# Windowed attention: who makes the two transposed copies of a strip's third step

### Which function is being tuned?

```python
xw = _window_partition(h)                      # 49 tokens a window
qkv = (xw @ qkv_w.T + qkv_b)                   # q, k, v: heads of 8 channels
attn = jnp.einsum('bhnd,bhmd->bhnm', q * SCALE, k) + rpb + mask
attn = jax.nn.softmax(attn, axis=-1)
o = jnp.einsum('bhnm,bhmd->bhnd', attn, v)     # then projection and residual
y = _layernorm(x); x = x + gelu(y @ w1.T + b1) @ w2.T + b2
```

### Which lines change?

The two copies of the third step (the halves of the probabilities that were computed three steps before) are no longer made by ScalarE around its second pair of GELUs. VectorE makes them with `tensor_copy`: the first between the third maximum and the block-diagonal product for the fourth step, the second between that product and the third sum. The copies of the other three steps stay on ScalarE. Waits and counts are the same.

```diff
@@ ScalarE
-                keep(2, 0)
                 if back:
                     gelu(1)
-                keep(2, 1)
-                if back:
                     act.preload_act_table_set(LN_EXP)
                 exp(2)
@@ VectorE
+                def keep(k, i):
+                    m = n + k - AV_LAG
+                    if exists(t, r + (k - AV_LAG) // STEPS):
+                        dve.wait_ge(transposed, 2 * m + i + 1)
+                        if i == 0 and (not isinstance(m, int) or m > 1):
+                            dve.wait_ge(attended, m - 1)
+                        V.tensor_copy(pt[(k - AV_LAG) % 2][i][:].rearrange("p j (a c) -> p (j a) c", a=2)[:, :, 0:WT],
+                                      T[:].rearrange("p (x c) -> p x c", c=64)[:, :, 0:WT]).then_inc(pt_kept, 1)
+
@@ VectorE
                 add(2)
                 peak(2)
+                keep(2, 0)
                 if exists(t, r):
                     blockdiag(3)
+                keep(2, 1)
                 total(2)
```

### Where does the old version spend its time?

How to read it: one execution, slowest core, us unless ns; L and a number is a source line. 1 busy time by engine, 2 the same in 40 slices (tenths; PEclk the granted TensorE clock), 3 DMA queues, 4 the chain that set the end, 5 groups by cost and what they waited for, 6 DMA issues and landing times.

```text
span 8623.3 us, 307873 instructions
## 1 busy us (share of the span) xinstructions
PE 7287.9 (85%) x109729; PEld 4576.7 (53%) x109729; DVE 6231.3 (72%) x30668; ACT 5139.2 (60%) x15592; POOL 2741.9 (32%) x3800
## 2 busy tenths in 40 slices
PE   7888888788888844677777777777999999999998
PEld 4555555455555521455554555545666666666665
DVE  6777777677777755666666666666888888888886
ACT  6777777677777754444444444444666666666664
POOL 4555555455555500000000000001444444444443
PEclk9999999899999966555555555555888888888887
DMA  0000000000000034100000000000111111111110
GB/s 22 12 12 12 12 12 12 16 19 20 21 19 21 19 96 135 31 11 11 11 11 10 11 10 11 11 11 19 30 29 30 30 30 30 30 30 30 29 29 25
DMA packets 610241, 208.48 MB, mean 24 GB/s; under 512 B 426976, under 2 KB 609424, under 8 KB 609696
## 3 DMA queue, kind: packets, MB, share of 16 engines
q1 hardware_dynamic: 609824, 202.09, 9.4%
HBM read 98.30 MB, written 103.55 MB: 23 GB/s over the span
## 4 chain that ended last, share of the span: by engine, by line
PE 46%; DVE 7%; ACT 4%; issue 2%; DMA 0%; POOL 0%; SPq 0%; DVEq 0%; POOLq 0%; ACTq 0%
PE g_G L1075 33%; DVE g_N L1384 5%; PE m_U L1145 5%; ACT g_rz L1253 4%; PE m_Y L1145 4%; PE m_A L1145 4%; DVE g_zh L1390 2%; PE m_B L1182 0%; PE m_B L1214 0%; DVE m_hm L1488 0%; DVE g_zh L1393 0%; DVE g_zh L1391 0%; ACT m_hg L1316 0%; PE m_B L1145 0%; DMA g_ident<-consts 0%
## 5 line engine op out<-in xcount | busy, mean ns | idle before, releaser
L1075 PE MATMUL g_G<-g_zh,g_wz 128*128 128x16 f16 (+1 forms) x28503 | 1607.9, 180 | 630.7 <-DVE g_zh L1390 613.2
L1075 PEld LDWEIGHTS g_G<-g_zh,g_wz 128*128 128x128 f16 x28503 | 1220.5, 104 | 1456.6 <-DVE g_zh L1390 1269.8
L1253 ACT ACTIVATE g_rz<-g_G 128x32 f32<-128x32 f32 x3168 | 634.0, 200 | 2263.8 <-PE g_G L1075 2261.3
L1075 PE MATMUL g_G<-g_zn,g_wh 128*128 128x16 f16 (+1 forms) x28503 | 1587.4, 178 | 0.0
L1384 DVE TENSOR_TENSOR_SCAN g_N<-g_rz,g_G 128x32 f32<-128x32 f32 x3168 | 724.8, 229 | 1069.0 <-ACT g_rz L1253 985.2
L1075 PEld LDWEIGHTS g_G<-g_zn,g_wh 128*128 128x128 f16 x28503 | 1174.9, 102 | 167.6
L484 POOL TENSOR_TENSOR s<-s,mx 128x784 f32<-128x784 f32 x512 | 866.5, 1692 | 945.2 <-DVE mx L568 916.6
L1255 ACT ACTIVATE g_omz<-g_rz,g_half_s 128x16 f32<-128x16 f32 x3168 | 974.8, 308 | 102.9
L1558 POOL TENSOR_TENSOR m_dif<-m_fw,m_rv 128x256 f32<-128x256 f32 x99 | 72.1, 728 | 3030.2 <-DVE g_h L1401 3030.2
L491 POOL TENSOR_TENSOR pn<-ex,rc 128x784 f32<-128x784 f32 x512 | 771.8, 1507 | 468.2 <-DVE rc L576 468.2
L1075 PE MATMUL g_G<-g_x,g_wi 128*128 128x128 f16 x3564 | 817.3, 301 | 0.0
(11 more groups left out here) (234 smaller groups left out, 13483.6 us busy)
## 6 DMA issues: line engine op xcount, KB each, us to landing
hist<-g_h SPq DMA_DIRECT2D x396, 64.0 KB, 2.0
m_res<-resid SPq DMA_DIRECT2D x198, 64.0 KB, 1.9
m_rv<-hist SPq DMA_DIRECT2D x396, 32.0 KB, 2.1
m_fw<-hist SPq DMA_DIRECT2D x396, 32.0 KB, 2.0
out<-m_y SPq DMA_DIRECT2D x198, 64.0 KB, 1.6
tok<-xo SPq DMA_DIRECT2D x64, 196.0 KB, 2.0
b_x<-tok SPq DMA_DIRECT2D x56, 224.0 KB, 3.1
resid<-b_res SPq DMA_DIRECT2D x56, 224.0 KB, 2.0
```

The costliest lines, as they stand in the source:

```text
L1075: return nc.tensor.matmul(dst, a, b, start=start, stop=True, skip_group_check=True)
L1253: A(rz[:, :, :, 1], RZ[u][:, :, j, :], ACT.Tanh, scale=0.5 * unscale).then_inc(rz_ready, 1)
```

### What were the times without the change?

| what | value |
|---|---|
| time, median of 3 runs | 8626.75 us (8620.35 to 8627.91) |
| profiled execution, its own time / span | 8625.18 us / 8623.3 us |
| busy in 0 to 1540 us (first layer) | PE 1350.96, DVE 1159.93, ACT 1178.68, POOL 800.96 us |
| granted TensorE clock, 0 to 1540 us / 1540 to 3080 us | 1.00 / 0.98 of full speed |
| copy of T, L412, ACT, 128x392 | x1024, mean 504 ns |
| subtraction, L484, POOL, 128x784 | x512, mean 1692 ns |
| one strip, first layer | 23.8 us: its third-step gh starts at 1007.00 and at 1030.81 |
| one strip, second layer | 22.4 us: a table load of L418 starts at 2399.91 and at 2422.36 |
| idle of DVE ahead of L574 (sum), 400 to 1400 us | 130.9 us, all ended by ACT L404 (42 strips) |
| idle of DVE ahead of L574 (sum), 1800 to 2800 us | 155.2 us, all ended by ACT L404 |

### What happened to the run time?

Run time went down by 0.96%.

| | before | after |
|---|---|---|
| time, median of 4 runs each | 8624.6 us (8620.35 to 8627.91) | 8544.76 us (8543.19 to 8548.07) |
| ratio, 95% interval | | 0.9904 [0.9891, 0.9917] |
| span of the profiled execution | 8623.3 us | 8541.3 us |
| one strip, first layer | 23.82 us | 23.21 us |
| one strip, second layer | 22.45 us | 21.71 us |

The last such update of the second layer starts at 3057.69 us before and at 2978.74 us after: 79 of the 82 us between the two spans are there by the end of the attention. The strips alone would make 64 x 0.61 + 64 x 0.74 = 86 us.

The account below looks back on a forecast made before the run. The prediction took each strip to be bound by a chain through ScalarE, VectorE and TensorE, with no engine full. 0.73 us less about 0.1 was put at 0.65 us; 128 strips give 83 us, forecast 8545 us, range 8518 to 8600.

Parts of the forecast that it names:

- The first copy: ScalarE, step three: removing it buys nothing, since the second pair of GELUs already waits 0.23 us for TensorE.
- The second copy and its wait: ScalarE, before the table load: removing both moves load, exponentials and sum forward by 0.73 us a strip.
- room for its new work: VectorE, before the third sum: two copies of about 0.55 us each fit inside 3.12 us of idle time.
- VectorE's copy: Each of the two copies on VectorE takes about 0.55 us, by its PSUM read of the same size.
- The block-diagonal product: VectorE, between the copies: meets GpSimd's subtraction, ends near 1009.4; the second copy then ends just ahead of its reader.
- A price: TensorE: second transposes about 0.35 us later, scores of step four at about 1010.5; about 0.1 us may be lost.
- The one step that missed: Both layers have the wait for the exponentials, so 0.65 us a strip over 128 strips gives 83 us.
- Everything behind the attention: The rest of the kernel after the attention strips: claimed unchanged.
- The strongest way to slower: VectorE's copy over 1 us or held up by GpSimd; fourth add slips 0.3 us a strip, 8665 us; slower 0.07.

### Why was the prediction right?

The forecast was 8545 us and the measured median 8544.76 us, against 8624.6 us before. That they agree to less than 1 us is luck; what the forecast had right is the mechanism and, within a few us, the size of the gain. Its sum took 83 us (128 strips of 0.65 us) off 8626.75 us (the kernel before, by three of its four runs), which makes 8543.75 us and not 8545 us, and a loss of 0.1 us from 0.73 us would have left 0.63 us a strip and not 0.65 us. Measured, the medians of the strips make 86 us, and the two profiled executions differ by 82 us.

A strip is one of the 128 pieces, 64 in each of two layers, that the attention works through. The main cause: the second of the two copies, with its wait for TensorE, stood on ScalarE between the second pair of GELUs and the table load that the exponentials need, and VectorE, TensorE and so the whole strip waited for those exponentials. Moved to VectorE, it frees 0.51 us of copy and 0.23 us of wait: in both layers the exponentials start 2.38 us behind the start of the GELUs instead of 3.12 us. With only that copy moved the kernel took 8529.05 us, ratio 0.9884 [0.9868, 0.9901]; with only the other copy moved, the same amount of work off ScalarE, it took 8652.59 us, ratio 1.0026 [1.0016, 1.0036].

Point by point:

- The first copy was said to be worth nothing on ScalarE, since the GELUs behind it wait for TensorE anyway. Right: that wait grew from 0.23 to 0.62 us, and the GELUs came no sooner.
- The second copy and its wait were said to be worth 0.73 us. Right: 0.74 us, and 21.71 us a strip in the second layer instead of 22.45 us. With both copies left on ScalarE but the second put behind the table load, 0.36 us came in the first layer, which is its wait of 0.23 us and an overlap of 0.12 us that a copy has with a following activation and did not have with the table load. The Trainium skill, in "ScalarE: Activation LUTs", section "What ACT_TABLE_LOAD costs", says that back-to-back ACTIVATEs overlap by about 93 ns; the trace agrees roughly, with 0.12 us.
- VectorE was said to have room for its new work. Right: its wait ahead of the third sum shrank from 3.12 to 0.37 us in the first layer and from 3.45 to 0.70 us in the second. It stayed open in every strip of the first layer and in all but two of the second.
- VectorE's copy was sized at 0.55 us, by another read of PSUM. It took 0.56 us on average, and 0.57 us where GpSimd was busy beside it.
- The block-diagonal product was said to meet GpSimd's subtraction and to end late, at no cost. Right: it took 1.61 us and ended 0.42 us behind the subtraction; with it put behind both copies it took 0.56 us and the strips stayed at 23.21 and 21.71 us. The Trainium skill, in "SBUF — State Buffer", section "SBUF: two separate sides", calls the port pair of VectorE and GpSimd an exclusive lock, which a VectorE operation with two SBUF inputs takes; the trace agrees (1.61 us beside GpSimd, 0.56 us without, and no delay of the copy from PSUM).
- A price was forecast for the transposes, which wait for the first copy: 0.35 us later, of which about 0.1 us would reach the fourth add. In the first layer that holds: the transposes start 0.38 us later and the scores of step four 0.41 us later. From the start of the reciprocal, over the fourth add, to the start of `f_xn` (the normalised input that q and k of the next strip are made from) it is 1.12 us instead of 1.00 us: the add starts 0.23 instead of 0.17 us behind the reciprocal's start and takes 0.97 instead of 0.91 us. So 0.61 us a strip came of 0.74 us. With the first copy left on ScalarE the 1.00 us was back and the strip took 23.08 us. These are the rows of that kernel in a strip of the first layer; in the changed one the three starts are 1012.06, 1012.29 and 1013.18, and the scores that the add reads end at 1012.22:

```profile
1008.87 0.25 DVE L583 RECIPROCAL rc<-sm 128x16 f32<-128x16 f32 x1
1009.04 0.91 DVE L569 TENSOR_TENSOR s<-P,rpb_l 128x784 f32<-128x784 f32 x1
...
1009.87 0.55 DVE L615 TENSOR_TENSOR f_xn<-FR,f_rs 128x392 f32<-128x392 f32 x1
```

- The one step that missed: the same 0.65 us was put on every strip of both layers. The second layer pays nothing (0.74 us a strip), because its third maximum ends 0.33 us earlier against the GELUs and the first copy is done when TensorE wants it: the transposes come 0.04 us later. The mean of 0.61 and 0.74 us lies near 0.65 us, so the sum did not show it.
- Everything behind the attention was said to be unchanged. Of the 82 us between the two profiled executions 3 us fall behind it, less than the 7.6 us over which the runs of the kernel before spread.
- The strongest way to slower was a VectorE copy of over 1 us, or one held up by GpSimd. Neither happened: 0.56 us, and 0.57 us beside GpSimd.

The change as made is not the best of its parts. The first copy brings nothing on VectorE and costs 0.13 us a strip in the first layer; with it left on ScalarE the kernel took 8529.05 us. The two ratios to before, 0.9904 [0.9891, 0.9917] and 0.9884 [0.9868, 0.9901], have overlapping intervals, so that this makes the whole kernel faster still rests mainly on the strips (23.08 against 23.21 us). The nearest comparison of whole times points the same way: the kernel with both copies on VectorE and the product behind them, whose strips are those of the changed one, ran beside it and took 8535.46 to 8545.66 us, against 8524.57 to 8536.11 us.

### What carries over to other kernels?

Before moving work off an engine, ask what stands behind it in that engine's order: work that stands ahead of a wait which remains is worth nothing, and work that has a wait of its own and stands ahead of what the other engines need is worth both its time and its wait. Then look at who reads the result: here VectorE came to one of the copies later than ScalarE had, TensorE started the next transposes 0.38 us later for it, and that cost 0.13 us a strip in one layer; in the other it was 0.04 us and cost nothing, so each layer has to be read for itself.

### What did the runs show of the hardware?

A copy on ScalarE costs less ahead of another activation than ahead of a table load: with the copy behind the table load the exponentials started 0.12 us before the copy in front of them had ended; in the kernel before, the table load started 0.01 us after the copy's end. In the kernel where VectorE made only the second copy, from the end of the GELUs over the table load to the start of the exponentials it is 1.32 us in all (1005.66 to 1006.98), of which the load takes 1.28 us. The Trainium skill, in "ScalarE: Activation LUTs", section "What ACT_TABLE_LOAD costs", puts a switch at about 2.66 us, with a drain of 1380 ns beside the load; here the measurement decides, and no such drain shows.

The block-diagonal product (VectorE, both inputs in SBUF) and the subtraction of GpSimd delay each other, whichever starts first. The product took 1.61 us when it started 0.31 us into the subtraction and 0.56 us when it started behind it; the subtraction took 1.75 us when it started 0.16 us into the product and 1.50 us when it started ahead of it. VectorE's copy out of PSUM took 0.57 us beside the same subtraction and 0.56 us on average.
